# Attention scores in 64-row halves, and the last expert's output added by itself

## The chip, the cores and the metric

The kernel runs on one core of a Trainium2 chip. Its engines are TensorE (PE; PEld is its weight load), VectorE (DVE), ScalarE (ACT) and GpSimd (POOL); SyncE (SP) issues the DMAs. The engines run their own queues in order and wait for each other by semaphores. The metric is the time of one execution in device microseconds, taken as the median of several.

## The reference, cut to what matters

A batch of 16 sequences of 56 rows with 128 features goes through a cross attention over 1500 keys and then through a block of causal self attention and a mixture of experts.

```python
x = x + xattn(_layernorm(x), ctx, ctx, mask, Wq, Wk, Wv, Wo)      # 16 heads of 64, 1500 keys
h = _rmsnorm(_layernorm(x), ln1_w)                                # the self attention's input
q, k = _rope((h @ wq), (h @ wk))                                  # 16 heads of 8, 8 key heads repeated
scores = einsum('bqhd,bkhd->bhqk', q, k) / sqrt(8)
scores = where(causal, scores, min)
ao = einsum('bhqk,bkhd->bqhd', softmax(scores), v)
y = _layernorm(x) + ao @ wo
gate, up = h2 @ w_gate[e], h2 @ w_up[e]                           # 8 experts of 448, h2 = rmsnorm(y)
moe = sum over e of (silu(gate) * up * weights[e]) @ w_down[e]    # weights: the top 2 of 8
out = x + y + moe
```

## The kernel before

The cross attention takes one sequence at a time: `step(b)` for b from 0 to 15, of 24 units each. A unit of PE transposes a slice of 125 keys of the probabilities (`turn`, L495: four tiles of 128 rows in units 0 to 11, three in units 12 to 23), computes a chunk of the scores of the next sequence (`score`, L482 to L484, 500 columns) and weighs the values with the slice of two units ago (`weigh`, L510 to L512). The f32 operands are split in a high and a low part, so that a product takes three matmuls. There are 21 chunks of scores and 24 units: `NO_SCORES` names, for even and for odd sequences, the three units that have none. ScalarE writes the high part of a transposed slice (L873), VectorE the low part (L1203), and PE's transposes two units on wait for that. VectorE also masks each chunk and takes its minimum (L1184, L1193), ScalarE takes the exponentials of a tile (L864), VectorE inverts the sums (L1198) and GpSimd multiplies (`normalise`, L1615) and turns the mask to a bias (`mask_bias`, L1608).

Two sequences are a pair. The work of a pair's self attention is dealt out over the units of two later steps by constants (`ATTEND_AT`, `TURN_ATT_AT` and so on): in steps 2 and 3 for the first pair, and so on to steps 14 and 15 for the seventh. In the odd step GpSimd multiplies the rotated keys with a selection of heads (`keys_by_head`, L1657, unit 3) into `k_heads`, where each head's keys stand in its own 8 rows and zeros in the others; its operand `head_sel` has `HG` = 4 heads. `attend(i, k)` computes the scores of all 16 heads of both sequences in the banks `misc[0]` and `misc[1]`, 8 heads of 56 columns in each. Part 0 first runs a bf16 pass that puts the causal mask in both banks (L591, 56 rows), then four f32 matmuls over 32 rows, one for each sequence and bank (L598); part 1, a unit later, is four more, for the other 32-row groups and the other 224 columns. An f32 matmul is two instructions in the trace. The units of both parts and unit 17 have no scores. VectorE then takes the maxima and subtracts (units 10 to 13), ScalarE takes the exponentials (L913, units 12 and 14) and PE transposes the probabilities (`turn_attention`, L608, units 13 and 15).

The last pair's self attention runs beside the experts. The experts' loop has 56 steps n, seven for each pair of experts and four pairs for each half of the sequences. On PE `inner(n)` (L716 to L718, six matmuls of 448 columns) makes gate and up, and `down(n - 4)` (L740 to L742, three) multiplies with the down weights, where `last_pair(n)` stands between the two. In its fourth step an expert pair's `down` has 64 rows for each of two experts. ScalarE computes silu and the high part, VectorE the product (L1491), GpSimd the low part (`low`, L1737). `ATTEND_L` = (8, 9) puts `attend` at steps 8 and 9, `VALUES_L` = 6 puts `keys_by_head` after GpSimd's `low(6)`. VectorE splits weights (L1483) in the steps of `SPLIT_1`.

`gate_expert(w)` multiplies an expert's output with its gate (L1505 or L1511) and adds it to `moeT` (L1513). When the eighth expert of a half is added, `turn_back(c)` transposes `moeT` in four pieces to `misc[c]` (L750) and `add_experts(c)` adds that to the result (L1528), which is then sent out. For the first half this is done at step 41, for the second after the loop: at the end stand `down(55)`, the multiplication, the addition, four transposes, the last addition and the DMA.

Of the kernel before, what the change touches and what calls it, by code (L numbers as in the profile page):

```python
# [39 lines left out]
ROW2 = 64  # L40
# [33 lines left out]
NO_SCORES = ((21, 22, 23), (8, 9, 17))  # L74
# [39 lines left out]
VALUES_AT, KEYS_AT, ATTEND_AT, TAKE_ATT_AT, TURN_ATT_AT, WEIGH_AT = 2, 3, (8, 9), (10, 12), (13, 15), 17  # L114
# [6 lines left out]
PROJECT_L, ROOTS_L, TURN_ROWS_L, QK_L, VALUES_L, ATTEND_L, TAKE_ATT_L, EXP_L, TURN_ATT_L = 0, (1, 2, 2, 3), 4, 5, 6, (8, 9), (9, 10), 11, (12, 13)  # L121
# [7 lines left out]
GROUP, HG = 32, 4  # L129


def xattn_ffn_kernel(nc: bass.Bass, t, out):

    ctx, cross, folding = ExitStack(), ExitStack(), ExitStack()
    with ctx:
# [24 lines left out]
        head_sel = kept("head_sel", [D, HG])  # L160
# [10 lines left out]
        k_heads = kept("k_heads", [D, 2, HG, SQ])  # L171
        causal = kept("causal", [SQ, HALF], BF16)
        ident_b = kept("ident_b", [SQ, ROWS], BF16)
# [134 lines left out]
        s_kh, s_att_half = sem("s_kh"), sem("s_att_half")  # L308
# [17 lines left out]
        s_moeT, s_moe, s_res, s_final = sem("s_moeT"), sem("s_moe"), sem("s_res"), sem("s_final")  # L326

# [30 lines left out]
        def _(sp):  # L358
# [40 lines left out]
            sp.dma_start(att[0:SQ, 0:HH, :], t["causal"]).then_inc(s_small, 16)  # L399
# [38 lines left out]
        def _(pe):  # L438
# [199 lines left out]
            def self_attention(b, u):  # L638
# [10 lines left out]
                if u in ATTEND_AT:  # L649
                    attend(i, ATTEND_AT.index(u))  # L650
# [1185 lines left out]
```

## Time and profile before

| | |
|---|---|
| median of 3 runs | 887.86 us (886.37 to 888.37) |
| profiled execution | 885.24 us, span of its instructions 883.2 us |
| PE busy | 854.7 us, 97% of the span |
| VectorE busy | 618.0 us, 70% |
| GpSimd busy | 573.4 us, 65% |
| ScalarE busy | 563.3 us, 64% |
| mean granted clock of PE | 0.997 |

The profile is one execution, and its spans are what the rows below are counted in. The last pair's stretch is that from about 751 us on. A row of PE gives the start of an instruction or of several alike, and the time until the last of them ends; matmuls are pipelined, so that the next starts before that, and what a matmul costs is read from start to start. "xN" is the number of instructions in the row. A share of busy time says nothing on which engine the others wait for; the waits and the chain do.

### The profile page before, as it was taken

How to read it: one execution, taken by the hardware profiler on the slowest of the kernel's cores; microseconds unless marked ns; L12 is line 12 of the kernel's file. 1: busy time of each engine (PE TensorE's matmuls, PEld its weight loads, DVE VectorE, ACT ScalarE, POOL GpSimd, SP SyncE). 2: the span in 40 equal slices, each digit the busy share in tenths (PEclk: the TensorE clock that was granted, in tenths of full speed). 3: DMA queues.
4: the chain of work that ended last, by engine and by line, in shares of the span. 5: the costliest groups of instructions: out<-in, count | busy, mean ns of one | idle time of the engine just before them, and what ended most of it. 6: DMA issues, size and time to landing. Idle time of an engine off the chain costs nothing.

```text
span 883.2 us, 15640 instructions
## 1 busy us (share of the span) xinstructions
PE 854.7 (97%) x5384; PEld 744.6 (84%) x5384; DVE 618.0 (70%) x1722; ACT 563.3 (64%) x1095; POOL 573.4 (65%) x517
## 2 busy tenths in 40 slices
PE   5989999999999999999999999999999999999997
PEld 4778898888888898889898989898989877878896
DVE  5577676768676767776777777676767667568554
ACT  3456765767576756675666566656666587665753
POOL 3665575956685678657774877577748657446654
PEclk9999999999999999999999999999999999999999
DMA  7141213021312130212121212121211030300000
GB/s 242 61 142 39 87 46 105 27 97 36 106 28 88 36 114 28 78 46 101 41 69 56 90 43 71 58 84 53 62 62 46 34 118 35 125 2 1 0 12 11
DMA packets 26696, 56.91 MB, mean 64 GB/s; under 512 B 3458, under 2 KB 20650, under 8 KB 26618
## 3 DMA queue, kind: packets, MB, share of 16 engines
q1 hardware_dynamic: 26618, 55.91, 19.6%
q8 instruction: 43, 0.70, 0.3%
q14 instruction: 35, 0.29, 0.1%
HBM read 55.44 MB, written 0.46 MB: 63 GB/s over the span
## 4 chain that ended last, share of the span: by engine, by line
PE 89%; DVE 3%; POOL 3%; ACT 2%; issue 2%; DMA 1%; SPq 0%; DVEq 0%; POOLq 0%; ACTq 0%
PE pT L495 17%; PE scores L482 8%; PE outT L510 8%; PE outT L512 8%; PE outT L511 8%; PE scores L483 8%; PE scores L484 8%; PE misc L467 4%; PE misc L522 3%; PE pT L740 2%; PE scores L716 1%; POOL p_rows L1615 1%; PE pT L741 1%; PE pT L742 1%; PE scores L718 1%
## 5 line engine op out<-in xcount | busy, mean ns | idle before, releaser
L1203 DVE TENSOR_TENSOR p_lo<-pT,p_hi 125x512 fp32r<-125x512 f32 (+1 forms) x384 | 239.0, 622 | 173.1 <-ACT p_hi L873 170.9
L873 ACT CAST p_hi<-pT 125x512 fp32r<-125x512 f32 (+1 forms) x384 | 203.8, 532 | 211.9 <-PE pT L495 210.0
L1615 POOL TENSOR_SCALAR p_rows<-p_rows,inv 128x1500 f32<-128x1500 f32 x112 | 171.7, 1533 | 136.5 <-DVE inv L1198 133.3
L1184 DVE CUSTOM_DVE_ANT_0 p_rows<-scores,bias_rows 128x500 f32<-128x500 f32 x336 | 224.7, 669 | 9.1 <-PE scores L484 9.0
L495 PEld LDWEIGHTS pT<-ident,p_rows 128*125 128x125 f32 x1344 | 194.6, 187 | 29.5 <-DVE p_lo L1203 7.7
L495 PE MATMUL pT<-ident,p_rows 128*125 128x128 f32 x1344 | 213.9, 275 | 5.5 <-DVE p_lo L1203 2.9
L864 ACT ACTIVATE p_rows<-p_rows,min_all 128x1500 f32<-128x1500 f32 x112 | 174.1, 1554 | 13.9 <-DVE min_all L1193 13.8
L1608 POOL TENSOR_SCALAR bias_rows<-raw_mask 128x1500 bf16<-128x1500 uint8 x112 | 161.4, 1441 | 27.8 <-DVE xn L1145 11.9
L482 PE MATMUL scores<-kT_hi,q_hi 128*128 128x500 f32 x336 | 159.4, 474 | 4.4 <-DVE min_part L1184 1.6
L510 PE MATMUL outT<-p_hi,v_hi 125*128 125x512 f32 (+1 forms) x384 | 147.1, 383 | 0.1
L512 PE MATMUL outT<-p_hi,v_lo 125*128 125x512 f32 (+1 forms) x384 | 140.4, 366 | 0.0
L511 PE MATMUL outT<-p_lo,v_hi 125*128 125x512 f32 (+1 forms) x384 | 140.2, 365 | 0.0
L483 PE MATMUL scores<-kT_hi,q_lo 128*128 128x500 f32 x336 | 131.3, 391 | 0.0
L484 PE MATMUL scores<-kT_lo,q_hi 128*128 128x500 f32 x336 | 131.1, 390 | 0.0
L1737 POOL TENSOR_TENSOR act_lo<-act_f,act_hi 128x448 fp32r<-128x448 f32 x56 | 65.8, 1179 | 57.7 <-ACT act_hi L1045 57.7
L511 PEld LDWEIGHTS outT<-p_lo,v_hi 125*128 125x128 f32 x384 | 73.1, 190 | 12.1
L510 PEld LDWEIGHTS outT<-p_hi,v_hi 125*128 125x128 f32 x384 | 72.2, 188 | 12.6 <-DVE p_lo L1203 0.4
L512 PEld LDWEIGHTS outT<-p_hi,v_lo 125*128 125x128 f32 x384 | 72.1, 188 | 8.6
L484 PEld LDWEIGHTS scores<-kT_lo,q_hi 128*128 128x128 f32 x336 | 63.6, 189 | 13.2
L1594 POOL TENSOR_TENSOR v_lo<-raw_v,v_hi 125x384 fp32r<-125x384 f32 x64 | 65.1, 1018 | 13.7 <-ACT v_hi L849 11.5
L482 PEld LDWEIGHTS scores<-kT_hi,q_hi 128*128 128x128 f32 x336 | 64.0, 191 | 8.2 <-issue 3.2
L1600 POOL TENSOR_TENSOR kT_lo<-raw_kT,kT_hi 128x500 fp32r<-128x500 f32 x42 | 53.2, 1267 | 27.0 <-ACT kT_hi L841 25.8
(216 smaller groups left out, 1182.6 us busy)
## 6 DMA issues: line engine op xcount, KB each, us to landing
raw_mask<-in_mask SPq DMA_DIRECT2D x112, 187.5 KB, 2.4
raw_kT<-in_ctxT SPq DMA_DIRECT2D x16, 750.0 KB, 4.2
raw_v<-in_ctx SPq DMA_DIRECT2D x16, 750.0 KB
up_raw<-in_w_up SPq DMA_DIRECT2D x4, 896.0 KB, 5.3
down_raw<-in_w_down SPq DMA_DIRECT2D x4, 448.0 KB, 6.0
w_q<-in_wqT SPq DMA_DIRECT2D x2, 256.0 KB, 4.3
w_k<-in_wkT SPq DMA_DIRECT2D x2, 256.0 KB, 4.9
w_vo<-in_wvT SPq DMA_DIRECT2D x1, 512.0 KB, 5.0
```

The costliest lines, as they stand in the source:

```text
L482: nc.tensor.matmul(o, q_hi[q][:, i, :], kT_hi[:, ks], start=True, stop=False)
L483: nc.tensor.matmul(o, q_lo[q][:, i, :], kT_hi[:, ks], start=False, stop=False)
L484: nc.tensor.matmul(o, q_hi[q][:, i, :], kT_lo[:, ks], start=False, stop=True).then_inc(s_scores, 1)
L495: mm = nc.tensor.transpose(pT[n % 2][0:KT, i * TR:(i + 1) * TR], p_rows[slot][:, j * KT:(j + 1) * KT], ident[:])
L510: nc.tensor.matmul(o, v_hi[:, vs], p_hi[w][:, 0:cols], start=(j == 0), stop=False)
L511: nc.tensor.matmul(o, v_hi[:, vs], p_lo[w][:, 0:cols], start=False, stop=False)
L512: nc.tensor.matmul(o, v_lo[:, vs], p_hi[w][:, 0:cols], start=False, stop=(j == NT - 1)).then_inc(s_pv, 1)
L864: nc.scalar.activation(p[:], p[:], ACT.Exp, scale=-1.0, bias=min_all[:, n:n + 1], accum_out=den[:, n:n + 1]).then_inc(s_exp, 1)
L873: nc.scalar.copy(p_hi[n % NP][:, 0:cols], pT[n % 2][0:KT, 0:cols]).then_inc(s_p_hi, 1)
L1184: nc.vector.tensor_tensor_reduce(out=p_rows[n % SLOTS][:, c * CH:(c + 1) * CH], in0=scores[g % 2][0:TR, 0:CH], in1=bias_rows[mask % MASKS] ...
L1203: nc.vector.tensor_tensor(p_lo[n % NP][:, 0:cols], pT[n % 2][0:KT, 0:cols], p_hi[n % NP][:, 0:cols], ALU.subtract).then_inc(s_p_lo, 1)
L1615: nc.gpsimd.tensor_scalar(p[:], p[:], inv[:, n:n + 1], 1.0, ALU.mult, ALU.mult).then_inc(s_p, 1)
```

## The change

There are two changes. In the self attention the two parts of `attend` become one: four f32 matmuls over 64 rows and 448 columns, after a causal pass over 128 rows (the rows from 56 on are zeros in the causal operand). `head_sel` and `k_heads` have 8 heads instead of 4, so `keys_by_head` writes 896 elements a partition instead of 448. `attend` stands in unit 8, and at step 9 for the last pair. A chunk of scores goes to unit 9, and unit 15 has none in its place.

At the end the eighth expert of the second half is not added to `moeT`. `turn_back(1)` and its `add_experts` handle the sum of the other seven, ahead of and beside `down(55)`; the eighth is multiplied with its gate into `hT`, which is free then, turned by `turn_last` to `misc[0]` and added by itself.

```diff
-NO_SCORES = ((21, 22, 23), (8, 9, 17))
+NO_SCORES = ((21, 22, 23), (8, 15, 17))
-VALUES_AT, KEYS_AT, ATTEND_AT, TAKE_ATT_AT, TURN_ATT_AT, WEIGH_AT = 2, 3, (8, 9), (10, 12), (13, 15), 17
+VALUES_AT, KEYS_AT, ATTEND_AT, TAKE_ATT_AT, TURN_ATT_AT, WEIGH_AT = 2, 3, 8, (10, 12), (13, 15), 17
-PROJECT_L, ROOTS_L, TURN_ROWS_L, QK_L, VALUES_L, ATTEND_L, TAKE_ATT_L, EXP_L, TURN_ATT_L = 0, (1, 2, 2, 3), 4, 5, 6, (8, 9), (9, 10), 11, (12, 13)
+PROJECT_L, ROOTS_L, TURN_ROWS_L, QK_L, VALUES_L, ATTEND_L, TAKE_ATT_L, EXP_L, TURN_ATT_L = 0, (1, 2, 2, 3), 4, 5, 6, 9, (9, 10), 11, (12, 13)
-        head_sel = kept("head_sel", [D, HG])
+        head_sel = kept("head_sel", [D, HH])
-        k_heads = kept("k_heads", [D, 2, HG, SQ])
-        causal = kept("causal", [SQ, HALF], BF16)
-        ident_b = kept("ident_b", [SQ, ROWS], BF16)
+        k_heads = kept("k_heads", [D, 2, HH, SQ])
+        causal = kept("causal", [128, HALF], BF16)
+        ident_b = kept("ident_b", [128, ROWS], BF16)
-            sp.dma_start(att[0:SQ, 0:HH, :], t["causal"]).then_inc(s_small, 16)
+            sp.dma_start(att[:, 0:HH, :], t["causal"]).then_inc(s_small, 16)
-            def attend(i, k):
-
-                if i == 0 and k == 0:
+            def attend(i):
+
+                if i == 0:
                     pe.wait_ge(s_cast, 3)
-                if k == 0:
-                    pe.wait_ge(s_kh, i + 1)
-                    pe.wait_ge(s_v_sb, i + 1)
-                    for c in range(2):
-                        nc.tensor.matmul(misc[c][0:ROWS, 0:HALF], ident_b[:], causal[:], start=True, stop=False)
-                else:
-                    pe.wait_ge(s_att_half, 2 * (i + 1))
+                pe.wait_ge(s_kh, i + 1)
+                pe.wait_ge(s_v_sb, i + 1)
+                for c in range(2):
+                    nc.tensor.matmul(misc[c][0:ROWS, 0:HALF], ident_b[:], causal[:], start=True, stop=False)

                 for two in range(2):
                     for c in range(2):
-                        rows = slice(GROUP * (2 * c + k), GROUP * (2 * c + k + 1))
-                        mm = nc.tensor.matmul(misc[c][ROW2 * two:ROW2 * two + SQ, HG * SQ * k:HG * SQ * (k + 1)],
-                                              batch(rot[rows, 1], two), k_heads[rows, two, :, :], start=False, stop=(k == 1))
+                        rows = slice(DH * c, DH * (c + 1))
+                        mm = nc.tensor.matmul(misc[c][ROW2 * two:ROW2 * two + SQ, 0:HALF], batch(rot[rows, 1], two),
+                                              k_heads[rows, two, :, :], start=False, stop=True)
                         if two == 1:
-                            mm.then_inc((s_att_half, s_att)[k], 1)
+                            mm.then_inc(s_att, 1)
...
             def turn_back(c):

-                pe.wait_ge(s_moeT, c + 1)
+
+                pe.wait_ge(*((s_moeT, 1), (s_sum, 2 * (E - 2)))[c])
                 pe.wait_ge(s_gc_sb, 2 * E)
...
+            def turn_last():
+
+                pe.wait_ge(s_moeT, 2)
+                pe.wait_ge(s_final, 1)
+                for k in range(HPAIRS):
+                    mm = nc.tensor.transpose(misc[0][0:ROWS, D * k:D * (k + 1)], hT[:, 128 * k:128 * k + ROWS], ident[:])
+                mm.then_inc(s_moe, 1)
...
+                if n == STEPS + LAG_E - 1:
+                    turn_back(1)
                 if n >= LAG_E:
                     down(n - LAG_E)
-            turn_back(1)
+            turn_last()
...
+                if w == 2 * E - 1:
+
+                    dve.wait_ge(s_h_lo, 2)
+                    dve.wait_ge(s_logits, 2)
+                    last = hT[:].rearrange("p (b n) -> p b n", n=ROW2)[:, :, 0:SQ]
+                    nc.vector.tensor_tensor(last, own, gate, ALU.mult).then_inc(s_moeT, 1)
+                    return
...
-            def add_experts(c):
-
-                dve.wait_ge(s_res, c + 1)
-                dve.wait_ge(s_moe, c + 1)
+            def add_experts(c, bank, done):
+
                 rows = z[0:ROWS, HPAIRS * c:HPAIRS * (c + 1), :]
-                nc.vector.tensor_tensor(rows, misc[c][0:ROWS, :].rearrange("p (t n) -> p t n", n=D), rows, ALU.add) \
-                    .then_inc(s_final, 1)
+                nc.vector.tensor_tensor(rows, bank[0:ROWS, :].rearrange("p (t n) -> p t n", n=D), rows, ALU.add) \
+                    .then_inc(done, 1)
...
+                if n == STEPS + LAG_E:
+                    dve.wait_ge(s_res, 2)
+                    dve.wait_ge(s_moe, 2)
+                    add_experts(1, misc[1], s_most)
...
-            add_experts(1)
+            dve.wait_ge(s_most, 1)
+            dve.wait_ge(s_moe, 3)
+            add_experts(1, misc[0], s_final)
```

## Rows read from the trace of the kernel before

**Rows 1.** The page's chain of work that ended last, by engine.

```profile
PE 89%; DVE 3%; POOL 3%; ACT 2%; issue 2%; DMA 1%; SPq 0%; DVEq 0%; POOLq 0%; ACTq 0%
```

**Rows 2.** Timeline of PE, step 5: start us, us, engine, line, out<-in, xcount.

```profile
282.63 0.39 PE L512 MATMUL outT<-p_hi,v_lo 125*128 125x512 f32 x1
282.86 0.60 PE L495 MATMUL pT<-ident,p_rows 128*125 128x128 f32 x4
283.22 0.48 PE L510 MATMUL outT<-p_hi,v_hi 125*128 125x512 f32 x1
...
283.77 0.39 PE L512 MATMUL outT<-p_hi,v_lo 125*128 125x512 f32 x1
284.09 0.59 PE L591 MATMUL misc<-causal,ident_b 56*120 56x448 bf16 x2
284.61 0.60 PE L598 MATMUL misc<-k_heads,rot 32*56 32x224 f32 x8
285.14 0.70 PE L495 MATMUL pT<-ident,p_rows 128*125 128x128 f32 x4
285.59 0.47 PE L510 MATMUL outT<-p_hi,v_hi 125*128 125x512 f32 x1
```

**Rows 3.** Chain in order of time: start us, us, what, xcount.

```profile
319.98 0.88 PE misc L522 x8
```

**Rows 4.** Timeline of PE beside the experts, two 64-row halves.

```profile
770.68 0.47 PE L740 MATMUL pT<-act_hi,down_hi 64*128 64x448 f32 x2
...
771.49 0.47 PE L716 MATMUL scores<-h_hi,up_hi 128*128 128x448 f32 x1
```

**Rows 5.** Timeline of ScalarE and PE, step 5, units 11 to 15.

```profile
291.02 1.55 ACT L864 ACTIVATE p_rows<-p_rows,min_all 128x1500 f32<-128x1500 f32 x1 [0.89 <-DVE min_all L1193]
...
296.62 0.58 ACT L913 ACTIVATE att<-att 120x448 f32<-120x448 f32 x1 [0.30 <-DVE att L1371]
...
297.66 0.57 PE L608 MATMUL misc<-ident,att 120*112 120x120 f32 x4
```

**Rows 6.** `keys_by_head` (ns min/median/max), and timeline of GpSimd, step 5; idle in brackets.

```profile
L1657 POOL TENSOR_TENSOR k_heads<-rot,head_sel x8: 924/935/1785, 182.7 to 772.7; 128x448 f32<-128x448 f32 x8
...
276.86 1.53 POOL L1615 TENSOR_SCALAR p_rows<-p_rows,inv 128x1500 f32<-128x1500 f32 x1 [0.65 <-DVE inv L1198]
...
287.35 1.53 POOL L1615 TENSOR_SCALAR p_rows<-p_rows,inv 128x1500 f32<-128x1500 f32 x1 [3.88 <-DVE inv L1198]
```

**Rows 7.** Timeline of PE, step 15, unit 15.

```profile
740.26 0.62 PE L608 MATMUL misc<-ident,att 120*112 120x120 f32 x4 [1.32 <-ACT att L913]
```

**Rows 8.** Timeline of PE, last pair.

```profile
772.63 0.36 PE L718 MATMUL outT<-h_hi,up_lo 128*128 128x448 f32 x1
774.54 0.59 PE L591 MATMUL misc<-causal,ident_b 56*120 56x448 bf16 x2 [1.55 <-POOL k_heads L1657]
...
775.60 0.74 PE L740 MATMUL pT<-act_hi,down_hi 128*128 128x448 f32 x1
...
779.14 0.60 PE L598 MATMUL misc<-k_heads,rot 32*56 32x224 f32 x8
```

**Rows 9.** Busy time by engine in a stretch, PEclk, DMA share, GB/s.

```profile
775.60:778.75 3.15, 3.15 (x12) 2.82 (x9) 0.93 (x1) 0.51 (x2) 0.00 (x0) 0.50 0.02 5
```

**Rows 10.** Timeline of VectorE, last pair.

```profile
772.05 1.65 DVE L1483 TENSOR_TENSOR up_lo<-up_raw,up_hi 128x896 fp32r<-128x896 f32 x1 [0.44 <-ACT up_hi L987]
```

**Rows 11.** Timeline of all engines, the tail.

```profile
875.96 1.12 DVE L1513 TENSOR_TENSOR moeT<-moeT,gated 128x448 f32<-128x448 f32 x1
...
876.65 0.47 PE L740 MATMUL pT<-act_hi,down_hi 128*128 128x448 f32 x1
...
877.56 0.62 DVE L1511 TENSOR_TENSOR gated<-pT,gate_cols 128x448 f32<-128x448 f32 x1 [0.48 <-PE pT L742]
878.22 0.62 DVE L1513 TENSOR_TENSOR moeT<-moeT,gated 128x448 f32<-128x448 f32 x1
...
878.90 0.65 PE L750 MATMUL misc<-ident,moeT 128*120 128x128 f32 x4 [1.38 <-DVE moeT L1513]
```

More of the change, by code:

```diff
@@ L128 @@
 HH = HA // 2
-GROUP, HG = 32, 4
+GROUP = 32
 def xattn_ffn_kernel(nc: bass.Bass, t, out):
@@ L307, in xattn_ffn_kernel @@
         s_qk, s_rope, s_v, s_v_sb = sem("s_qk"), sem("s_rope"), sem("s_v"), sem("s_v_sb")
-        s_kh, s_att_half = sem("s_kh"), sem("s_att_half")
+        s_kh = sem("s_kh")
         s_att, s_att_sub, s_att_exp = sem("s_att"), sem("s_att_sub"), sem("s_att_exp")
@@ L326, in xattn_ffn_kernel @@
         s_moeT, s_moe, s_res, s_final = sem("s_moeT"), sem("s_moe"), sem("s_res"), sem("s_final")
+        s_most = sem("s_most")
         def low_parts(e, k):
@@ L648, in self_attention @@
                     values(i)
-                if u in ATTEND_AT:
-                    attend(i, ATTEND_AT.index(u))
+                if u == ATTEND_AT:
+                    attend(i)
                 if u in TURN_ATT_AT:
@@ L765, in last_pair @@
                     values(i)
-                if n in ATTEND_L:
-                    attend(i, ATTEND_L.index(n))
+                if n == ATTEND_L:
+                    attend(i)
                 if n in TURN_ATT_L:
@@ L892, in set_up @@
                 act.wait_ge(s_small, 16 * SMALL)
-                nc.scalar.copy(causal[:], att[0:SQ, 0:HH, :]).then_inc(s_cast, 1)
-                nc.scalar.copy(ident_b[:, 0:ROW2], ident[0:SQ, 0:ROW2]).then_inc(s_cast, 1)
-                nc.scalar.copy(ident_b[:, ROW2:], ident[0:SQ, 0:SQ]).then_inc(s_cast, 1)
+                nc.scalar.copy(causal[:], att[:, 0:HH, :]).then_inc(s_cast, 1)
+                nc.scalar.copy(ident_b[:, 0:ROW2], ident[:, 0:ROW2]).then_inc(s_cast, 1)
+                nc.scalar.copy(ident_b[:, ROW2:], ident[:, 0:SQ]).then_inc(s_cast, 1)
                 act.wait_ge(s_clear, 2)
@@ L1573, in last_pair @@
                 if n == ADD_BACK:
-                    add_experts(0)
+                    dve.wait_ge(s_res, 1)
+                    dve.wait_ge(s_moe, 1)
+                    add_experts(0, misc[0], s_final)
             add_attention(PAIRS - 2)
@@ L1654, in keys_by_head @@
                 pool.wait_ge(s_rot, i + 1)
-                shape = [D, 2, HG, SQ]
+                shape = [D, 2, HH, SQ]
                 keys = rot[:, 0, :].rearrange("p (b n) -> p b n", n=ROW2)[:, :, 0:SQ]
@@ L1768, in _constants @@
     sin = np.tile(np.concatenate([-np.sin(angle), np.sin(angle)], axis=1), (2, HA)).T[:, :ROWS]
-    causal = np.where(np.arange(SQ)[None, :] > np.arange(SQ)[:, None], np.float32(-BIG), np.float32(0.0))
+    causal = np.zeros((128, SQ), np.float32)
+    causal[:SQ] = np.where(np.arange(SQ)[None, :] > np.arange(SQ)[:, None], np.float32(-BIG), np.float32(0.0))
     v_sel = np.zeros((2, SQ, HA // 2, 2, DA), np.float32)
@@ L1776, in _constants @@
     return {"cos": cos.astype(np.float32), "sin": sin.astype(np.float32),
-            "causal": np.tile(causal, (1, HH)).reshape(SQ, HH, SQ).astype(np.float32), "v_sel": v_sel.reshape(2 * SQ, D),
-            "head_sel": np.tile(np.repeat(np.eye(HG, dtype=np.float32), DA, axis=0), (HA // HG, 1)), "expert_sel": high_and_low,
+            "causal": np.tile(causal, (1, HH)).reshape(128, HH, SQ).astype(np.float32), "v_sel": v_sel.reshape(2 * SQ, D),
+            "head_sel": np.tile(np.repeat(np.eye(HH, dtype=np.float32), DA, axis=0), (2, 1)), "expert_sel": high_and_low,
             "rank_tri": np.broadcast_to(np.tril(np.ones((E, E), np.float32), -1), (128, E, E)).copy(),
```

## The prediction

> **What bounds the kernel now.** I read the chain of work that ended last first: TensorE (PE) holds 89% of it and every other engine 3% or less [rows 1]. PE time taken out of a stretch where PE never waits is therefore time taken off the end; PE time taken out where PE waits for another engine is worth nothing. So each piece of the change was looked up in PE's own timeline, with the question whether PE waits there. There are four places: the attention units of the six steps with odd b from 3 to 13, the same units in step 15, the last pair beside the experts, and the tail.
>
> **Steps 3 to 13, the attention itself.** In step 5 PE runs without a gap [rows 2]. `attend` costs there: part 0 from 284.09 to 285.14, 1.05 us (0.52 for the two causal passes, 0.53 for the four f32 matmuls, which are eight instructions); part 1, whose eight instructions are alike, another 0.53. Around each part there is a price for entering and leaving. From L512 to the next row PE takes 0.32 us when an attention part follows (283.77 to 284.09) and 0.23 when the transposes follow (282.63 to 282.86); the transposes behind a part take 0.45 (285.14 to 285.59) against 0.36 (282.86 to 283.22). That is 0.09 twice for each part. In all 1.05 + 0.53 + 4 x 0.09 = 1.94 us for a pair.
>
> After the change one part is left, with the same number of streamed columns: four matmuls of 448 instead of eight of 224. What eight concurrent instructions cost is worked out so. An f32 instruction of 128 columns takes 0.88/8 = 0.11 us [rows 3], 0.86 ns a column. Eight instructions of 224 columns, one after the other, would be 1.54 us; they take 0.53. So they run four at a time, in two rounds of 0.19, and 0.15 is fixed. With 448 columns the rounds are 0.385 each: 0.77 + 0.15 = 0.92. This needs four 64-row by 64-column quadrants to run side by side. No row shows quite that. The rows show the halves of it: 32-row groups with both column halves at once [rows 2], and 64-row halves at once, where six matmuls of 448 columns take 0.81 us, 770.68 to 771.49 [rows 4], which one after the other, at 448/512 of 0.23, would take 1.2. I take four at a time. The causal passes go over 128 rows, as the matmuls ahead of them do, so the 0.09 for entering moves behind them; I take 0.48 for the pair of passes and that switch (between 0.43, if half of it is saved, and 0.52, if nothing). New total 0.48 + 0.92 + 0.09 = 1.49, a saving of 0.45 (0.41 to 0.50) a pair, 2.7 us for six.
>
> [...]
>
> **The units that move.** A score chunk moves from unit 15 to unit 9 and the ones between each run a unit earlier. PE's sum is unchanged. What can go wrong is unit 15: `turn_attention(1)` waits for ScalarE's exponential, and with no scores ahead of it PE comes there a chunk sooner after unit 15's transposes, three matmuls at the 0.23 of 282.63 to 282.86, 0.69 us. Now the exponential starts at 296.62 and takes 0.58, and PE's transposes start at 297.66: slack 0.46 [rows 5]. But ScalarE's `exponentials` of the next batch stood idle for 0.89 us before 291.02, waiting for a minimum from unit 10's scores; those now come in unit 9, so ScalarE and VectorE, which run without a break from there to the exponential, are about 0.6 us earlier against PE. Following both queues by their durations, I estimate the exponential done 0.2 us before PE asks. I cost this at nothing; without that cover it is up to 0.45 a step, the whole gain.
>
> GpSimd: `keys_by_head` doubles to 896 elements. It takes 0.935 now [rows 6], so 0.93 more. Behind it stands `mask_bias`, `split_values`, then `normalise`, which is idle for 0.65 before 276.86: that covers two thirds, and tile 4 is then 0.3 late for the transposes of unit 12, which come well after 285.59 [rows 2], 7 us and more after this `normalise`, 276.86 + 1.53, ends. The `mask_bias` moved ahead of the third `normalise` falls into 3.88 us of idle time [rows 6]. Nothing for both. The longer causal load and the copies in step 1 are far from their use: nothing.
>
> **Step 15.** PE is not the bound here; it waits 1.32 us for the exponential in unit 15 [rows 7], which hangs on ScalarE and VectorE work behind `turn_normal` of unit 8. With all of `attend` ahead of it, `turn_normal` starts later: part 0 was 1.05 + 0.09, the new one 0.48 + 0.92, 0.26 more, the waits below it follow, and the PE time saved in unit 9 is lost in the wait. I take a loss of 0.2 (between 0.3 and a gain of 0.45).
>
> **The last pair, beside the experts.** This is where most is at stake. PE finishes `inner(8)` near 772.84 and waits 1.55 us for `k_heads` [rows 8]. [...] The nine matmuls of `down(4)` and `inner(9)`, 775.60 to 779.14, take 3.54 us; at full clock, 0.2 each as above, 1.8. Now `attend` stands one step later, so those nine go into the wait: PE is through at 772.84 + 1.8 = 774.6. `k_heads` needs 0.93 more. Its one call here took 1785 ns against 935 [rows 6], and the VectorE operation running when it came, started 772.05, ended near 773.6 [rows 10]; 0.93 from there is 774.5, the row. So it waited for that operation, and I take 773.6 + 1.87 = 775.5 (776.3 if all of it doubles from 1.78). PE waits 0.8 instead of 1.6, does `attend` in 1.4 and is where it now is at 779.14 + 0.53 = 779.67 at about 776.9: a gain of 2.7 (1.9 at the late bound), if the clock holds. If it falls for as long as before, half of 3.15, 1.6, is given back.
>
> [...]
>
> **The tail.** Before, behind `down(55)`: VectorE multiplies (877.56), adds (878.22), PE turns (878.90), VectorE adds to the result [rows 11]. The 0.66 to 0.68 of the add to `moeT` goes. But `turn_back(1)` stands in PE's queue ahead of `down(55)` and waits for expert 14's sum, 875.96 + 1.12 = 877.08, while `down(55)` now starts at 876.65. With 0.06 to start (from 878.22 + 0.62 to 878.90) and 0.36 for four transposes (as 282.86 to 283.22 [rows 2]), `down(55)` starts at 877.50, 0.85 late. VectorE's add of the other experts' sum ends, by my estimate, 0.1 after `down(55)` is there. Net 0.85 + 0.1 - 0.66 = 0.3 us lost (0 to 0.5).
>
> **Sum.** 2.7 - 0.2 + 2.7 - 0.3 = 4.9 us. The profiled execution took 885.24 us (span 883.2) and would take 880.3; the median of the timed runs is 2.6 above it, 887.86, so 883.0.
>
> **Rivals.** (A) The forecast, 883.0: 0.50. (B) The clock falls after too, or the timed runs of before mostly did without the slow stretch, which the one trace can't tell: 1.6 less, 884.6: 0.22. [...] (C) Unit 15 makes PE wait, the in-loop gain is eaten: 4.9 - 2.7 = 2.2, 885.7: 0.13. The slack of 0.2 is worked out through nine operations. (D) Only two quadrants at a time: two more rounds' worth, 0.77 a pair, on eight pairs 6.2 us: 889.2: 0.04. (E) The other side: quadrants of 64 rows one at a time, in L598 of every attention unit. Eight instructions at 0.385 are 3.08 instead of 0.77, 2.3 a pair, 18.5 us: 901.5: 0.04. It decides against the kernel once the eight cost 4.9/8 = 0.6 us more than 0.92 each pair. Against D and E speak [rows 4]. (F) Nothing to be seen, the small waits of several engines eating all: 0.07, near 887.
>
> **Range.** 0.2% is 1.8 us, about what this kernel's timing can tell. Lower end 887.86 less all terms at their best (3.0 + 2.9, nothing lost in step 15 and the tail): 882.0. Upper end: C together with the late `k_heads` (0.8) gives 886.5. A, B and C hold 0.85. Faster by more than 0.2% (below 886.1): A, B and 0.09 of C, 0.81; within: the rest of C, F and half of D, 0.13; slower: E and the other half of D, 0.06.
>
> **What would show it.** In the trace after: from L512 to the next batch's transposes in an odd step's unit 8 one attention piece of about 1.4 us, L598 eight instructions in 0.92 (1.7 or 3.2 under D or E); unit 9 with scores and no attention; unit 15 with no PE wait before L608 (C: a wait for ScalarE in six steps); the granted clock at 1.00 through the last pair and the wait for `k_heads` near 0.8; in the tail four transposes between the last two `down`s. The prediction is wrong if the quadrants don't overlap, if PE waits in unit 15, or if the clock falls elsewhere.

## Result, and the profile after

| | before | after |
|---|---|---|
| median, first timing (4 runs each) | 887.27 us (886.37 to 888.37) | 879.22 us (878.35 to 879.90) |
| profiled execution | 885.24 us | 878.56 us |
| span of it | 883.2 us | 876.5 us |
| median, later timings | 883.27 us (82 runs, 881.42 to 889.52) | 878.43 us (8 runs, 877.47 to 880.89) |

The first timing gives a ratio of 0.9908 (95% interval 0.9891 to 0.9926), a gain of 8.05 us against 4.9 forecast, and 879.2 lies under the range, whose lower end was 882.0. The second, on one chip with 25 runs of the kernel before, gives 0.9941 (0.9919 to 0.9964): 5.2 us less, by the medians 5.55. The ratio and the medians can differ by a microsecond where the runs spread as they do here, so both are given below. The two intervals share only 0.9919 to 0.9926. The two profiled executions differ by 6.68 us.

Where they differ is read from PE's starts in each stretch of the two traces, and set beside the forecast's terms:

| stretch, read from start to start on PE | before | after | gain | forecast |
|---|---|---|---|---|
| up to the first transposes of step 0 | 48.96 | 47.53 | 1.43 | 0 |
| from there to the first of step 15 | 666.27 | 663.46 | 2.81 | 2.7 |
| from there to `inner(0)` | 36.29 | 36.53 | -0.24 | -0.2 |
| `inner(6)` to `inner(13)` | 19.95 | 16.96 | 2.99 | 2.7 |
| from `inner(55)` to the start of the last VectorE operation | 7.20 | 7.47 | -0.27 | -0.3 |

The remaining stretches are equal within 0.04. The edited stretches give 5.29 us, where the forecast had 4.9. The 1.43 at the start are in no edited line; what they go with is shown under e1 and e11.

The unit with the attention, step 5, timeline of PE of the changed kernel [rows 2]:

```profile
280.96 0.60 PE L496 MATMUL pT<-ident,p_rows 128*125 128x128 f32 x4
...
281.87 0.39 PE L513 MATMUL outT<-p_hi,v_lo 125*128 125x512 f32 x1
282.10 0.54 PE L591 MATMUL misc<-causal,ident_b 128*120 128x448 bf16 x2
282.57 0.98 PE L596 MATMUL misc<-k_heads,rot 64*56 64x448 f32 x8
283.48 0.70 PE L496 MATMUL pT<-ident,p_rows 128*125 128x128 f32 x4
283.93 0.48 PE L483 MATMUL scores<-kT_hi,q_hi 128*128 128x500 f32 x1
```

L513 to the causal passes is 0.23 (281.87 to 282.10): nothing to enter. The passes take 0.47, the eight instructions over 64 rows 0.91 with the way out, the transposes behind them 0.45 instead of 0.36. In all 1.47 for 1.94; the forecast had 0.48, 0.92 and 0.09 for these terms, 1.49.

The same step's unit 15, ScalarE and PE of the changed kernel [rows 5]:

```profile
294.32 0.60 ACT L922 ACTIVATE att<-att 120x448 f32<-120x448 f32 x1
...
295.28 0.57 PE L606 MATMUL misc<-ident,att 120*112 120x120 f32 x4
```

The exponential is done at 294.92, PE starts its transposes at 295.28 and doesn't wait. Unit 15 takes 1.28 us, 0.67 less than before. PE had 0.46 us to spare there before [rows 5], so with 0.67 less ahead of it it would wait 0.2 if ScalarE were no earlier. It has 0.36 to spare, so ScalarE is 0.57 earlier against PE. The place of it is the exponentials of the next tile, which start straight behind the work ahead of them here, and stand idle for 0.89 us again in e8, where unit 9 has no scores:

```profile
288.33 1.55 ACT L873 ACTIVATE p_rows<-p_rows,min_all 128x1500 f32<-128x1500 f32 x1
```

```profile
287.83 1.55 ACT L873 ACTIVATE p_rows<-p_rows,min_all 128x1500 f32<-128x1500 f32 x1 [0.89 <-DVE min_all L1202]
```

Step 15, the transposes of unit 9 on PE and VectorE's `hT` (the first step to the experts' input): before, after, and in e6, which puts `turn_normal` ahead of the attention:

```profile
729.54 0.60 PE L495 MATMUL pT<-ident,p_rows 128*125 128x128 f32 x4
731.47 0.73 DVE L1249 TENSOR_SCALAR hT<-scores,ln_w 128x512 f32<-128x512 f32 x1
```

```profile
725.52 0.60 PE L496 MATMUL pT<-ident,p_rows 128*125 128x128 f32 x4
727.46 0.73 DVE L1258 TENSOR_SCALAR hT<-scores,ln_w 128x512 f32<-128x512 f32 x1
```

```profile
726.02 0.70 PE L496 MATMUL pT<-ident,p_rows 128*125 128x128 f32 x4
728.05 0.73 DVE L1257 TENSOR_SCALAR hT<-scores,ln_w 128x512 f32<-128x512 f32 x1
```

Counted from the step's first transposes (715.24, 710.98 and 711.52), PE's of unit 9 come at 14.30, 14.54 and 14.50, and `hT` at 16.23, 16.48 and 16.53. `hT` stands in VectorE's queue behind the low part of unit 9's slice, and that waits for those transposes. The wait for the exponential in unit 15 is 1.32 us in all three.

The last pair, timelines of PE and GpSimd, and the stretch with PEclk [rows 6, 8, 9]. A line of a stretch gives its ends, its length, the busy time of PE, PEld, DVE, ACT and POOL, PEclk, the DMA share and GB/s:

```profile
770.39 0.36 PE L716 MATMUL outT<-h_hi,up_lo 128*128 128x448 f32 x1
771.29 0.59 PE L591 MATMUL misc<-causal,ident_b 128*120 128x448 bf16 x2 [0.54 <-POOL k_heads L1679]
771.81 0.98 PE L596 MATMUL misc<-k_heads,rot 64*56 64x448 f32 x8
772.71 0.47 PE L738 MATMUL pT<-act_hi,down_hi 128*128 128x448 f32 x1
```

```profile
768.70 2.54 POOL L1679 TENSOR_TENSOR k_heads<-rot,head_sel 128x896 f32<-128x896 f32 x1
```

```profile
767.00:771.00 4.00, 3.75 (x21) 2.87 (x17) 3.59 (x6) 3.62 (x7) 4.00 (x3) 1.00 0.00 0
771.00:775.00 4.00, 3.71 (x21) 2.54 (x22) 3.83 (x6) 0.96 (x3) 3.29 (x3) 1.00 0.00 0
```

The nine matmuls of `down(4)` and `inner(9)` are now ahead of the causal passes, PE waits 0.54 us, and the granted clock stays at 1.00. `k_heads` took 2.54 us from 768.70 to 771.24. A VectorE operation of 1.67 us had started at 768.01, so `k_heads` ended 1.56 behind that one's end; before, half the elements ended 0.78 behind theirs (774.48 and 773.70).

The tail, all engines [rows 11]:

```profile
868.98 1.12 DVE L1529 TENSOR_TENSOR moeT<-moeT,gated 128x448 f32<-128x448 f32 x1
...
869.32 0.37 PE L740 MATMUL pT<-act_hi,down_lo 128*128 128x448 f32 x1
...
870.15 0.65 PE L749 MATMUL misc<-ident,moeT 128*120 128x128 f32 x4 [0.46 <-DVE moeT L1529]
...
870.56 0.46 PE L738 MATMUL pT<-act_hi,down_hi 128*128 128x448 f32 x1
...
870.91 0.69 DVE L1542 TENSOR_TENSOR z<-misc,z 120x512 f32<-120x512 f32 x1 [0.81 <-PE misc L749]
...
871.51 0.61 DVE L1521 TENSOR_TENSOR hT<-pT,gate_cols 128x448 f32<-128x448 f32 x1
...
872.18 0.65 PE L758 MATMUL misc<-ident,hT 128*120 128x128 f32 x4 [0.77 <-DVE hT L1521]
872.94 0.69 DVE L1542 TENSOR_TENSOR z<-misc,z 120x512 f32<-120x512 f32 x1 [0.81 <-PE misc L758]
```

The last `down` starts at 870.56. Before, it started at 876.65, 0.34 behind the last start of the one ahead of it (876.31); here that place would be 0.34 behind 869.32, at 869.66. It is 0.9 late, since PE waits 0.46 for VectorE's `moeT` and does the four transposes from 870.15 on first. The addition to `moeT` behind it is gone, which gives 0.66 back.

### The profile page after: what moved, and what is told of

Same layout as the page of the kernel before. It is cut to its first block, busy times and chain, and to the rows that moved or that the text cites. A ratio compares the mean times of both kernels' runs of the same rounds, so it can differ in the third digit from the quotient of the medians.

```text
span 876.5 us, 15523 instructions
## 1 busy us (share of the span) xinstructions
PE 847.4 (97%) x5324; PEld 740.9 (85%) x5324; DVE 618.3 (71%) x1722; ACT 564.1 (64%) x1095; POOL 581.6 (66%) x517
## 4 chain that ended last, share of the span: by engine, by line
PE 87%; DVE 3%; POOL 3%; ACT 3%; issue 2%; DMA 1%; SPq 1%; DVEq 0%; POOLq 0%; ACTq 0%
PE pT L496 16%; PE scores L483 8%; PE outT L511 8%; PE outT L513 8%; PE outT L512 8%; PE scores L484 8%; PE scores L485 8%; PE misc L468 3%; PE misc L523 3%; DMA raw_v<-in_ctx 1%; PE pT L738 1%; POOL p_rows L1637 1%; PE scores L714 1%; PE pT L739 1%; PE pT L740 1%
## 5 line engine op out<-in xcount | busy, mean ns | idle before, releaser
L513 PE MATMUL outT<-p_hi,v_lo 125*128 125x512 f32 (+1 forms) x384 | 140.4, 366 | 0.0
L513 PEld LDWEIGHTS outT<-p_hi,v_lo 125*128 125x128 f32 x384 | 72.1, 188 | 8.6
```

Of the source, the lines that this page charges most:

```text
L513: nc.tensor.matmul(o, v_lo[:, vs], p_hi[w][:, 0:cols], start=False, stop=(j == NT - 1)).then_inc(s_pv, 1)
```

## Experiments

The runs stand in the order in which they were made. "Before" is each time the kernel before, timed on the same chip between the others. e1 to e4 share one chip and 25 runs of it, e5 to e8 another and 19, e9 to e12 a third and 26; with the 12 of e1 these are the 82.

**e1, the kernel before again, and e2, the changed kernel again.** No edit.

> The kernel before, unchanged, timed against itself. The trace pair shows 5.2 us of the change (2.8 in the steps, 0.24 lost in step 15, 2.9 in the last pair, 0.27 lost in the tail) and 1.4 us at the start, where nothing was changed and the granted clock rose at another moment; the medians differ by 8.05. Theory 'clock': the rest is the chance of where the granted clock rises and falls, so this kernel's runs spread over 2 us or more among themselves and one of its traces rises at another time than 27.8 us. Theory 'fixed': the clock at the start follows the program, this trace rises near 27.8 us again and all runs stay within 0.5 us of the median.

> The changed kernel again. Theory 'clock': ratio to the kernel before anywhere from 0.991 to 0.995, other runs give a gain of 5 to 6 us, and the start takes another time than 47.5 us to the first transposes of step 0. Theory 'fixed': again 8 us less (0.991), first transposes at 47.5 us.

e1: 883.18 us (881.95 to 889.14, 12 runs) beside 883.98 (25 runs of the same program): ratio 1.0008 (0.9985 to 1.0032). e2: 878.43 (877.47 to 880.89, 8 runs), ratio 0.9941. The first four timings of before, 886.4 to 888.4, lie in the upper part of a wide spread. The traces say what part of it can be seen. e1's last pair:

```profile
772.55 0.36 PE L718 MATMUL outT<-h_hi,up_lo 128*128 128x448 f32 x1
774.47 0.59 PE L591 MATMUL misc<-causal,ident_b 56*120 56x448 bf16 x2 [1.55 <-POOL k_heads L1657]
...
775.51 0.47 PE L740 MATMUL pT<-act_hi,down_hi 128*128 128x448 f32 x1
...
777.52 0.60 PE L598 MATMUL misc<-k_heads,rot 32*56 32x224 f32 x8
```

```profile
774.00:777.00 3.00, 2.53 (x17) 1.78 (x18) 2.45 (x3) 0.17 (x1) 1.50 (x2) 1.00 0.03 5
```

The wait of 1.55 us is the same as in [rows 8], but the clock holds at 1.00, and the nine matmuls from 775.51 to 777.52 take 2.01 us instead of 3.54. `inner(6)` to `inner(13)` is 18.44 us for 19.95. Of the traces with before's last pair in it unchanged (before, e1, e4, e11) one shows a fall there. So the same program loses 1.5 us there or doesn't.

At the start, the first transposes of step 0 come between 46.5 and 49.3 us in all fourteen traces. They fall in groups by the clock. It rises first at 25.4 to 28.2 us in before, e1, e2 and e4, and the transposes come at 48.0 to 49.3. It rises at 19.9 to 20.6 and holds in e7, e8 and e9: 46.5 to 46.9. In the other seven (after, e3, e5, e6, e10, e11, e12) it rises at 20.2 or sooner but falls again at 21.2 to 23.6: 46.9 to 48.7. The 1.43 us between the two first traces are of this kind: before rises at 28.0, after at 15.7, with a fall from 22.5 to 25.9. A trace's record of the clock begins with the first rise, and the view gives 1.00 ahead of it too (e2, 22:28), so the level there is read from the matmuls. In e2 one of 500 columns behind another takes 0.62 us from 22.81 to 26.14 and 0.39 from 28.26 on. It takes 0.62 in after too from 23.59 to 24.43, where PEclk is 0.50 (22.6:25.9), so I take the low level as 0.50. PE in before, and in e11, which has matmuls put ahead of everything (see below):

```profile
21.89 0.76 PE L482 MATMUL scores<-kT_hi,q_hi 128*128 128x500 f32 x1 [1.50 <-DVE q_lo L1168]
...
23.27 0.62 PE L482 MATMUL scores<-kT_hi,q_hi 128*128 128x500 f32 x1
```

```profile
20.89 0.51 PE L482 MATMUL scores<-kT_hi,q_hi 128*128 128x500 f32 x1 [3.97 <-DVE q_lo L1171]
```

PE waits here for VectorE's `q_lo` in every trace. With the clock low until 19.9 or later it waits 1.5 to 2.0 us, with the clock up at 15.7 or sooner 2.5 to 4.2. So a TensorE that is faster by then mostly waits longer: its scores start at 20.9 to 22.5 us in all fourteen. Behind that wait the level counts: these matmuls start 0.42 us apart at the low level and 0.22 to 0.23 at the high one.

The spread goes with the mean granted clock that each run reports (82 runs of the kernel before, timed beside the experiments):

```
mean granted clock   runs   lowest   median   highest
0.991 to 0.992         10   886.68   887.9    889.14
0.993 to 0.995         10   883.98   884.9    889.52
0.996 to 0.998         29   882.22   883.2    886.08
0.999 to 1.000         33   881.42   882.65   884.02
```

13 of the 82 reach 886.4, where the first four began. Four draws out of four from such a sixth would be rare, so something about that first timing may have been different too; no run settles it. The mean leaves out the time before the first rise: in e2's trace the matmuls show it low until 28.2 us, and its run reports 1.000. Then 0.991 to 0.992 against 0.999 is, by my estimate over 855 us, 12 to 14 us more at 0.50, which could cost half of that, 6 to 7 us, where PE is busy throughout (nine matmuls took 3.54 us in before's fall and 2.01 in e1). The medians differ by 5.2. So a run at 0.991 would have to fall several times, where before's trace falls once before its last microseconds; no trace caught such a run.

Of the 34 runs of kernels with the changed attention and no work added at the start (after, e2, e3, e6, e7, e8, e10) none is under 0.996. "Clock" holds and "fixed" falls: the runs spread, and e2's first transposes come at another time than those of the first trace of the same program, 49.34 for 47.53.

**e3, the attention change alone, and e4, the tail change alone.**

e3 is the changed kernel with every tail edit undone, e4 the kernel before with every one of them made. e4's edit on PE and, in `gate_expert`, on VectorE:

```diff
+                if n == STEPS + LAG_E - 1:
+                    turn_back(1)
                 if n >= LAG_E:
                     down(n - LAG_E)
-            turn_back(1)
+            turn_last()
...
+                if w == 2 * E - 1:
...
+                    nc.vector.tensor_tensor(last, own, gate, ALU.mult).then_inc(s_moeT, 1)
+                    return
```

> The attention change alone, the tail as before. By the account of the traces 5.5 us less than before apart from what the start does (2.8 in the steps, -0.24 in step 15, 2.9 in the last pair): 0.3 us quicker than the whole change. If the tail hides more of the gain than its rows show (rival), it is slower than the whole change.

> The tail change alone, attention as before. By the forecast's term 0.3 us slower than before (0.27 by the trace pair), within what the timing can tell: ratio 1.000. From the last down's start to the last addition it should take 2.4 us instead of 3.0, and that down should start 0.9 us later against the one before it. Rival: the tail gave part of the unexplained 3 us: ratio 0.997.

e3: 879.19 us (6 runs), ratio 0.9940 (0.9916 to 0.9964). Against e2's 878.43 it is 0.8 slower, where 0.3 quicker was expected; with 878.4 to 879.7 in the one and 877.5 to 880.9 in the other, 0.3 is under what the timing can tell, and the rival is not ruled out by it. e4: 883.45 (12 runs), 0.9989 (0.9974 to 1.0005), no change that can be told, as forecast. The traces do tell it: from `inner(55)` to the start of the last VectorE operation e3 takes 7.20 us and e4 7.48, as 7.20 before and 7.47 after. In e4 the last `down` starts 0.89 later against the one ahead of it, and from it to the last addition it is 2.39 us for 3.01. In e4 no run was under 0.996, though its last pair has the old wait.

**e5, the wait for the keys taken out of the kernel before.** GpSimd makes them straight behind the rotation.

```diff
                 if n == QK_L:
                     rotated(last)
-                if n == VALUES_L:
                     keys_by_head(last)
```

> The kernel before, with the last pair's keys by head made one step earlier, straight behind the rotation, so that TensorE does not wait for them beside the experts. The runs of before fell in three groups by mean granted clock: 0.997 to 0.999 near 882 to 884 us, 0.993 to 0.995 near 884 to 889, 0.991 near 888. Theory 'the wait lets the clock fall': without the wait no run has a mean clock under 0.996, all lie within 2 us of each other, and the median is 1.5 to 3.5 us under that of before. Rival 'the clock falls wherever it likes': runs of 0.991 to 0.995 come as often as before (10 of 37), and the gain is the wait alone, 1.5 us.

881.45 us (879.92 to 882.14, 12 runs) against 882.74: ratio 0.9976 (0.9962 to 0.9990). The wait is gone, 772.34 follows on the matmuls without an idle bracket:

```profile
772.34 0.59 PE L591 MATMUL misc<-causal,ident_b 56*120 56x448 bf16 x2
772.86 0.60 PE L598 MATMUL misc<-k_heads,rot 32*56 32x224 f32 x8
```

`inner(6)` to `inner(13)` is 16.74 us, 1.7 less than with the wait and the clock held (18.44 in e1 and e4). The gain is 1.3 us by the medians and 2.1 (0.9 to 3.4) by the ratio, so the timing doesn't part the theory's 1.5 to 3.5 from the rival's 1.5. No run was under 0.996, where the rival had a quarter of them so, and the spread is 2.2 us. That speaks for "the wait lets the clock fall"; but e4, with the wait, had none either in as many runs, so the twelve don't prove it.

**e6, three things mended in the changed kernel.**

```diff
-                if n == STEPS + LAG_E - 1:
-                    turn_back(1)
                 if n >= LAG_E:
                     down(n - LAG_E)
+            turn_back(1)
             turn_last()
...
-                if n == STEPS + LAG_E:
-                    dve.wait_ge(s_res, 2)
-                    dve.wait_ge(s_moe, 2)
-                    add_experts(1, misc[1], s_most)
...
+            dve.wait_ge(s_res, 2)
+            dve.wait_ge(s_moe, 2)
+            add_experts(1, misc[1], s_most)
             dve.wait_ge(s_most, 1)
...
-                    if b >= 2:
-                        self_attention(b, u)
                     if last and u == TURN_0:
                         turn_normal(0)
+                    if b >= 2:
+                        self_attention(b, u)
```

The turn back of the experts up to the last one, and its addition, now come behind the last `down` and the last multiplication; `turn_normal(0)` comes ahead of the attention; and with these goes the edit of e5.

> The changed kernel with three things mended: the last pair's keys made straight behind the rotation, the sum of the other experts turned behind the last down instead of ahead of it and added behind the last expert's multiplication, and in step 15 the rows' transposes put ahead of the attention's scores. By the rows: 0.5 us for the wait on the keys, 0.9 in the tail (the last down no longer 0.9 late), 0.25 or more in step 15, in all 1.6 us less than the changed kernel, 6.8 less than before, ratio 0.992. If the tail is bound by VectorE instead (rival), it gains 0.3 and the sum is 1.0.

878.58 us (8 runs), ratio 0.9948 (0.9929 to 0.9967), not under the changed kernel's 0.9941, where 0.992 was expected. The trace takes it apart. The tail is 6.55 us for 7.47, the 0.9 as expected. Step 15, to its last transposes, is 34.20 us for 34.14: nothing, since unit 9's transposes stand behind both pieces in either order (lines above). The last pair is 17.40 for 16.96, 0.44 longer: PE comes to the attention 0.6 sooner, but then waits 1.62 us for ScalarE's exponentials instead of 0.56. PE in e6, and in the changed kernel:

```profile
779.98 0.62 PE L606 MATMUL misc<-ident,att 120*112 120x120 f32 x4 [1.62 <-ACT att L921]
```

```profile
778.98 0.62 PE L606 MATMUL misc<-ident,att 120*112 120x120 f32 x4 [0.56 <-ACT att L922]
```

ScalarE's exponentials hang on VectorE's maxima, and those on what VectorE does before. With the keys earlier, GpSimd's product starts 0.32 us ahead of a VectorE operation instead of 0.69 behind its start. It takes 1.69 us instead of 2.54, but VectorE's two splits then take 2.31 and 2.06 us instead of 1.67 and 1.51, and the first maxima start 1.06 later against `inner(6)`. VectorE in e6:

```profile
768.63 2.31 DVE L1491 TENSOR_TENSOR up_lo<-up_raw,up_hi 128x896 fp32r<-128x896 f32 x1 [0.44 <-ACT up_hi L995]
...
771.93 2.06 DVE L1491 TENSOR_TENSOR down_lo<-down_raw,down_hi 128x896 fp32r<-128x896 f32 x1
```

**e7, the causal pass over 56 rows in the changed kernel.**

```diff
-        causal = kept("causal", [128, HALF], BF16)
-        ident_b = kept("ident_b", [128, ROWS], BF16)
+        causal = kept("causal", [SQ, HALF], BF16)
+        ident_b = kept("ident_b", [SQ, ROWS], BF16)
...
```

> The changed kernel with the causal pass over 56 rows, as before. By the forecast's term the causal passes take 0.06 us more each pair (the switch of shape for entering comes ahead of them, 0.09, and a smaller one behind), unit 8 of an odd step 2.57 us instead of 2.51. If a change of shape costs nothing by itself (rival), 2.51. If most of the gain of 0.48 a pair came from the 128 rows, 2.7.

```profile
281.01 0.39 PE L513 MATMUL outT<-p_hi,v_lo 125*128 125x512 f32 x1
281.33 0.59 PE L591 MATMUL misc<-causal,ident_b 56*120 56x448 bf16 x2
281.85 0.98 PE L596 MATMUL misc<-k_heads,rot 64*56 64x448 f32 x8
282.75 0.70 PE L496 MATMUL pT<-ident,p_rows 128*125 128x128 f32 x4
```

878.67 us, in one run. Entering costs 0.32 again (281.01 to 281.33) and the passes 0.52: 0.09 and 0.05 more. Unit 8 takes 2.65 us for 2.52. So 0.14 of the 0.47 a pair comes from the 128 rows, more than the 0.06 of the expectation, less than a rival that gives them most. The prediction itself had 0.13, 0.61 less 0.48; the 0.06 misread it.

**e8, unit 9 left free and scores in unit 15.**

```diff
-NO_SCORES = ((21, 22, 23), (8, 15, 17))
+NO_SCORES = ((21, 22, 23), (8, 9, 17))
```

> The changed kernel with no scores in unit 9, as before, and scores in unit 15 instead. TensorE's sum is the same: if it alone is the bound there, steps 3 to 13 take 42.40 us as in the changed kernel. If the earlier scores relieve ScalarE and VectorE (rival C's cover), this kernel waits nowhere either, since unit 15 has its scores ahead of the transposes again. Only a wait at score chunks (L483 or its like for min_part) would make it longer, by 0.1 to 0.4 a step.

877.82 us, in one run. Step 5 takes 42.41 us for 42.40. Moving the chunks is worth nothing in either direction, and no wait appears: with its scores back in unit 15 PE comes there later, and ScalarE, idle again for the 0.89 us shown above, comes later too.

**e9, the keys of the last pair computed twice in the kernel before.**

```diff
                 pool.wait_ge(s_rot, i + 1)
+                if i == PAIRS - 1:
+                    then(nc.gpsimd.tensor_tensor(k_heads[:], ...))
```

> The kernel before with the last pair's keys by head computed twice, one after the other, so that TensorE waits about 1 us longer there (2.5 instead of 1.6). Without the wait (e5) no run had a mean clock under 0.996. Theory 'the wait lets the clock fall': with the longer wait nearly every run loses the clock, so most runs are at 0.995 or less and the median is 3 us or more over that of before, of which the wait itself is 1. Rival: the median is 1 us over before and the share of runs at 0.991 to 0.995 is as before, a quarter.

```profile
773.64 0.59 PE L591 MATMUL misc<-causal,ident_b 56*120 56x448 bf16 x2 [2.56 <-POOL k_heads L1661]
```

```profile
774.80:777.80 3.00, 3.00 (x12) 2.70 (x9) 0.00 (x0) 0.35 (x1) 0.72 (x1) 0.50 0.00 0
```

884.92 us (883.54 to 887.26, 12 runs), 1.35 over before, ratio 1.0010 (0.9993 to 1.0026). The wait is 2.56 us, 1.0 more, and this trace has the fall. By the median the theory's 3 us is missed and the rival's 1 us is nearer. Most runs at 0.995 or less were expected, and two of twelve are, no more than the rival's quarter. One run of twelve is at 0.999 or above, where 33 of 82 are without the edit, and none is at 0.991. So a longer wait may go with more runs that lose a little clock, but not with the runs at 0.991.

**e10, only the tail mended.** The pieces of e6's diff that are of the tail.

> The changed kernel with only the tail mended: the other experts' sum is turned behind the last down, and added behind the last expert's multiplication. e6 had that too and its tail took 10.02 us against 10.93; what e6 lost was 0.4 us in the last pair with the early keys and 0.05 in step 15. So here the tail is 10.02, the last pair 16.97, the whole 0.9 less than the changed kernel: 5.9 under before, ratio 0.9933. Rival: the last pair's 0.4 in e6 was not from the early keys and comes again.

```profile
869.46 0.37 PE L740 MATMUL pT<-act_hi,down_lo 128*128 128x448 f32 x1
...
869.81 0.48 PE L738 MATMUL pT<-act_hi,down_hi 128*128 128x448 f32 x1
...
870.54 0.60 PE L749 MATMUL misc<-ident,moeT 128*120 128x128 f32 x4
870.74 0.63 DVE L1520 TENSOR_TENSOR hT<-pT,gate_cols 128x448 f32<-128x448 f32 x1 [0.50 <-PE pT L740]
871.28 0.68 DVE L1541 TENSOR_TENSOR z<-misc,z 120x512 f32<-120x512 f32 x1
...
871.42 0.65 PE L758 MATMUL misc<-ident,hT 128*120 128x128 f32 x4 [0.28 <-DVE hT L1520]
872.18 0.69 DVE L1541 TENSOR_TENSOR z<-misc,z 120x512 f32<-120x512 f32 x1 [0.22 <-PE misc L758]
```

877.84 us (6 runs), ratio 0.9927 (0.9903 to 0.9952). It is the quickest by median of those with more than one run, in the trace 0.90 us under the changed kernel in the tail (6.57 for 7.47), and the last pair is 17.05, so what e6 lost there came with the early keys. The last `down` is on time at 869.81, four transposes run under VectorE's multiplication, and its two additions stand on either side of the last transposes. It beats the kernel before; that it beats the changed one only the trace shows, the two weren't timed on one chip.

**e11 and e12, TensorE kept at work from the start, in both kernels.**

```diff
+            pe.wait_ge(s_clear, 1)
+            for _ in range(5):
+                nc.tensor.matmul(pT[0][:, :], v_heads[:, 0, 0:2, :]..., v_heads[:]..., start=True, stop=True)
             for g in FOLD_ORDER:
                 fold_weights(0, g)
```

> The kernel before with five f32 matmuls of 512 columns over a zeroed tile at TensorE's start, in the time in which it waits for the first weights. [...] Theory 'the start's spread is the clock's': with work from about 1 us on, the clock is up before the first products, the transposes come at 45 to 46.5 us, and the median is 1.5 to 3 us under before. Rival: the start hangs on the DMAs and VectorE, and the time of the transposes stays within 46.5 to 49.3.

> The changed kernel with the same five matmuls at the start. If they hold the clock up in both, this kernel against e11 shows the change without the start's chance: 4.1 us less where the clock of before holds in the last pair, 5.6 where it falls, and the runs of this one spread less than those of e11.

```profile
21.98 0.76 PE L483 MATMUL scores<-kT_hi,q_hi 128*128 128x500 f32 x1 [4.17 <-DVE q_lo L1180]
```

e11: 883.46 us (881.85 to 885.59, 12 runs), ratio 0.9992 (0.9975 to 1.0008). e12: 879.84 (879.56 to 880.87, 9 runs), ratio 0.9952 (0.9934 to 0.9970). The clock does rise earlier, at 7.5 us in e11 and 4.6 in e12, but the first transposes come at 46.90 and 47.85, inside the old spread, as the rival has it. Two things take the gain. PE waits 3.97 us (e11) and 4.17 (e12, above) for VectorE's `q_lo` instead of before's 1.50, and starts on the scores at 20.89 and 21.98, where before did at 21.89. And the clock falls again, from 21.2 to 24.6 in e11, and from 14.8 to 18.2 and 21.6 to 25.0 in e12. The added work isn't needed for such a fall: five traces without it have one at 22.3 to 23.6. With the work in both, the change is worth 3.6 us between the medians, less than the 4.1 expected where the clock holds. e12's nine runs lie within 1.3 us of each other and e11's twelve within 3.7, as expected in kind.

## Why the prediction was right and wrong

**The attention in steps 3 to 13: right.** 0.45 a pair was forecast, 0.47 measured, 2.81 us for 2.7. Eight instructions of 448 columns take 0.91 us against the 0.92 worked out for four 64 by 64 quadrants at once; two at a time would be 1.7 and one at a time 3.2, so D and E fall. The split held too: 0.13 of the gain was put on the passes and on entering, and e7 has 0.14.

**The units that move: right.** PE waits in none of them, with the score in unit 15 or in unit 9 (e8), so C falls. The cover that the forecast rested on came as worked out: ScalarE 0.57 us earlier against PE for 0.6, and 0.36 us to spare in unit 15 for 0.2. Without it PE would have waited about 0.2.

**Step 15: right in its size and nearly in its reason.** 0.24 was lost for 0.2, and 0.26 more work ahead of what follows was the reason given. It isn't `turn_normal` that carries it on, since putting that ahead (e6) brings nothing back, but unit 9's transposes, which stand behind the attention and `turn_normal` in either order. VectorE's low part and then `hT` wait for them, and all up to the exponential of unit 15 comes 0.24 later.

**The last pair: right in its mechanism, mis-sized.** Forecast 2.7, measured 2.99 against the one trace of before. `k_heads` was taken as a full 1.87 after VectorE's operation ended at 773.6. The part left behind that end was 0.78 before and doubled to 1.56. So it ended 8.14 after its `inner(6)` (7.41 before), where the forecast had 8.4, and PE waited 0.54 for 0.8. A doubling of the whole 1.78, the forecast's late bound, falls. Against a run in which the clock of before holds (e1) the gain is 18.44 - 16.96 = 1.5. The forecast put the fall at 1.6, half of the 3.15 us at 0.50 in [rows 9], and it is 1.5. What brings a fall on no run shows: behind the wait of 1.55 us one trace of four has it, behind that of 2.56 (e9) the one trace there is.

**The tail: right.** 0.27 lost for 0.3; e4 has it alone and e10 mends it.

**What failed: the base under the sum, and with it the range.** The sum was made against the profiled execution and carried over: "the median of the timed runs is 2.6 above it, 887.86, so 883.0". The terms held, 4.9 forecast and 5.29 in the traces, and the second timing has 5.2 (3.2 to 7.2). The first timing's 8.05 is 5.29 from the edited stretches, 1.43 from the start, for which the sum had no term, and 1.3 that the pair of traces doesn't show, since the profiled execution of before lies 2.0 under its median and that of after 0.7 under its own. The median of the changed kernel moved by 0.8 between the two timings and that of before by 4.0: three runs of before were taken for its usual time, and of 82 later ones 23 are over 884.5 and 13 over 886.3. The profiled execution below all of them was the sign, and the forecast named it and drew nothing from it. Its rival B gave the clock's chance one sign only, that the timed runs of before might lose less than the trace shows; that they had lost more, and the changed kernel loses nothing, was missing, and with it a lower end near 878. That the later medians differ by 4.8, nearly the forecast's 4.9, is partly luck: the last pair's term counts a fall of the clock that three of four traces of before's last pair don't have, and without it the terms measured add up to 3.8. Where the other microsecond comes from stays open; the start and the falls that no trace caught can give it.

Why the first runs of before were so slow stays open. None of 34 runs with the changed attention is under 0.996, and 20 of 82 of before are, so the two programs differ in this; but e4 and e5, both with the old attention, have none in 24 either, so it isn't shown that the attention is what takes it away. That the wait for the keys is the place is only argued: e5 speaks for it, e4 and e9 don't.

## What to carry to other kernels

Work a change out per stage from start to start on the bounding engine, and here each term came out to 0.3 us or better; but hold the sum to a base of many runs, and when the profiled execution lies outside the timed ones, widen the range on both sides by that difference. Here the 2.6 us would have brought the lower end to 879.4, where 879.2 was measured. Matmuls over 32 rows in two parts were better done as one part over 64 rows with twice the columns, 0.47 us for each pair of sequences, with a 128-row pass ahead of them, entered in 0.23 us where one of 56 rows took 0.32; it needs an operand with more zeros, and the engine that writes it must have the time. Before placing work ahead of a late matmul, compare when its operand is ready with when that matmul now starts: the same four transposes cost 0.9 us ahead of the last `down` and nothing behind it. And an engine made faster ahead of a wait for another one gains nothing: in e11 PE waited 3.97 us where it had waited 1.50.

## What the runs showed of the hardware that was not expected

- The same program spread from 881.42 to 889.52 us (82 runs on three chips, the highest of each 889.52, 887.07 and 888.95). The ten runs with a mean granted clock of 0.991 to 0.992 have a median of 887.9, the 33 at 0.999 to 1.000 one of 882.65. With the attention changed 34 runs, at 0.996 to 1.000, lay between 876.99 and 880.89.
- The same wait of 1.55 us was followed by 3.15 us at a granted clock of 0.50 in before (775.60:778.75), and by 1.00 in e1 (773:782), e4 and e11 (767:783).
- GpSimd's product over 896 elements took 2.54 us when a VectorE operation had started 0.69 us ahead of it (after, 768.70 and 768.01), and 1.69 when it started 0.32 first (e6, 768.31 and 768.63); then the VectorE operation took 2.31 us instead of 1.67.
- The clock first rose at 15.5 us (e6) to 28.2 (e2) without work put ahead, at 4.6 (e12) and 7.5 (e11) with it; in seven of fourteen traces it fell again, at 14.8 us (e12) to 23.6 (e3, e5). The mean granted clock of a run leaves out the low time before the first rise: e2's run reports 1.000, with matmuls of 500 columns that take 0.62 us from 22.81 to 26.14 and 0.39 from 28.26 on.
